# A gated graph network on one core: the first twelve microseconds in another order

## What was changed

Pair 0's features are loaded in two halves, one on each of two queues, and VectorE waits for the second half after two chunks. The first adjacency is loaded ahead of pair 2's features, the second behind the transposes of pair 0, the fourth right behind the third; even and odd ones count on their own semaphores. TensorE does two fewer clock-keeping matmuls, forms the first layer's product and the first two maxima before it transposes w_hh, and layer 1's product before w_hh's maximum. VectorE copies the first layer's transpose before it takes the layer weights' maximum, does the first comparison in two halves between the steps of the scales, and pair 2's statistics behind them. The comparisons of the third and fourth adjacency are cut in two, and the aggregation waits for each half by itself. At the end GpSimd adds the third chunk of the last residual ahead of the last state products and the fourth between them. The counts of `v_done` follow the new order; the waits' names do too.

```diff
         s_x_in = [sem(f"x_in{i}") for i in range(GP)]
+        s_x_half = sem("x_of_pair_0_second_half_in")
         s_x_later = sem("x_later")
-        s_adj_first = sem("adj_first_in")
-        s_adj_in = sem("adj_later_in")
+        s_adj_even = sem("adj_of_pairs_0_2_and_later_in")
+        s_adj_odd = sem("adj_of_pairs_1_and_3_in")
         s_out = [sem(f"out_sent{i}") for i in range(2)]
...
         s_a = sem("a_ready")
+        s_a_half = sem("a_first_half_ready")
         s_agg = sem("agg_done")
...
 
-        IH, WL0, WL, HH, ROWS, MAX, V_0, MAX_HH = range(1, 9)
+        IH, WL0, WL, V_0, MAX, HH, ROWS, V_1, MAX_HH = range(1, 10)
 
         def v_done(l):
 
-            return V_0 if l == 0 else MAX_HH + l
+            return (V_0, V_1)[l] if l < 2 else MAX_HH + l - 1
 
...
 
+        def adj_in_done(q):
+
+            return (s_adj_odd, q // 2 + 1) if q < GP and q % 2 else (s_adj_even, q // 2 + 1 if q < GP else q - 1)
+
         def n_home(k, i):
...
             def load_adj(q, w):
-                wait(sp, s_adj_in, 16 * (q - 1))
                 wait(sp, s_a, before(q))
-                sp.dma_start(adj_in[w][:, :, :], adj_v[q]).then_inc(s_adj_in, 16)
+                sp.dma_start(adj_in[w][:, :, :], adj_v[q]).then_inc(adj_in_done(q)[0], 16)
 
...
                 if k == 0:
-                    load_adj(3, 1)
                     load_x(GP)
...
 
-            load_first_x(0)
+            sp.dma_start(xs[:, 0, 0:2, :], x_v[0, :, 0:2, :]).then_inc(s_x_in[0], 16)
             load_first_x(1)
             sp.dma_start(ih_raw, w_ih.rearrange("(g f) e -> f g e", g=3)).then_inc(s_w_in[0], 16)
             sp.dma_start(w_raw, weight.rearrange("l d e -> d l e")).then_inc(s_w_in[2], 16)
             sp.dma_start(hh_raw, w_hh.rearrange("(g f) e -> f g e", g=3)).then_inc(s_w_in[1], 16)
+            load_adj(0, 0)
             load_first_x(2)
-            sp.dma_start(adj_in[0][:, :, :], adj_v[0]).then_inc(s_adj_first, 16)
-            sp.dma_start(adj_in[1][:, :, :], adj_v[1]).then_inc(s_adj_in, 16)
             for part, ready in enumerate((s_h0hi, s_h0lo)):
                 sp.wait_ge(ready, 1)
                 sp.dma_start_transpose(hT[:, 0, part, :].rearrange("p (c q) -> p c q", c=CH),
                                        hN[:, 0, part, :, :].rearrange("p c d -> p (c d)")).then_inc(s_ht_first, 16)
+            load_adj(1, 1)
             load_first_x(3)
             first_features(1)
             load_adj(2, 0)
+            load_adj(3, 1)
             first_features(2)
...
                 pe.wait_ge(s_ident, 1)
-                keep_clock(12, p_s)
+                keep_clock(10, p_s)
                 pe.wait_ge(s_w_in[0], 16)
...
                 t.then_inc(s_pe_setup, 1)
+                pe.wait_ge(s_ih_copied, 1)
+                pe.wait_ge(s_wl0_copied, 1)
+                layer_weights(0)
+                pe.wait_ge(s_max, 1)
+                for i in range(2):
+                    t = nc.tensor.matmul(p_max[:, i * D:(i + 1) * D], w_max[:, i:i + 1].to_broadcast([128, 128]),
+                                         ident_b[:, :], start=True, stop=True)
+                t.then_inc(s_pe_setup, 1)
                 pe.wait_ge(s_w_in[1], 16)
                 for g in range(3):
                     t = nc.tensor.transpose(p_hn[:, g * D:(g + 1) * D], hh_raw[:, g, :], ident[:, :])
                 t.then_inc(s_pe_setup, 1)
                 pe.wait_ge(s_small_in, 48)
                 nc.tensor.transpose(p_rows, rows[:, :], ident[0:70, 0:70]).then_inc(s_pe_setup, 1)
-                pe.wait_ge(s_max, 1)
-                for i in range(2):
-                    t = nc.tensor.matmul(p_max[:, i * D:(i + 1) * D], w_max[:, i:i + 1].to_broadcast([128, 128]),
-                                         ident_b[:, :], start=True, stop=True)
-                t.then_inc(s_pe_setup, 1)
-                pe.wait_ge(s_ih_copied, 1)
-                pe.wait_ge(s_wl0_copied, 1)
-                layer_weights(0)
+                pe.wait_ge(s_copied, 1)
+                layer_weights(1)
                 pe.wait_ge(s_max, 2)
                 nc.tensor.matmul(p_max_hh, w_max[:, 2:3].to_broadcast([128, 128]), ident_b[:, :],
                                  start=True, stop=True).then_inc(s_pe_setup, 1)
-                pe.wait_ge(s_copied, 1)
-                layer_weights(1)
                 pe.wait_ge(s_copied, 2)
...
                     wait(pe, s_h0lo, pair + 1)
-                    wait(pe, s_a, pair + 1)
+                    if pair < 2:
+                        wait(pe, s_a, pair + 1)
                     if k == 0:
                         pe.wait_ge(s_weights, 1)
                 else:
                     wait(pe, s_hn[w], 16 * (half(a - GP) + 1))
                 wait(pe, s_agglo, a - 1)
                 for b in range(2):
+                    if first(k + 1) and pair >= 2:
+                        if b == 0 and pair < GP:
+                            wait(pe, s_a_half, pair - 1)
+                        else:
+                            wait(pe, s_a, pair + 1)
                     for m in range(4):
...
 
+                act.dma_start(xs[:, 0, 2:4, :], x_v[0, :, 2:4, :]).then_inc(s_x_half, 16)
                 act.wait_ge(s_ones, 1)
...
 
+            def first_adjacency(b):
+
+                return nc.vector.tensor_scalar(A[:, 0, 2 * b:2 * b + 2, :], adj_in[0][:, 2 * b:2 * b + 2, :],
+                                               0.0, S_A, ALU.not_equal, ALU.mult)
+
             def weight_scales():
 
                 dve.wait_ge(s_pe_setup, MAX)
                 chained(nc.vector.tensor_reduce(top[:, 0:2], p_max.rearrange("p (i c) -> p i c", i=2),
                                                 AX.X, ALU.max))
                 mark(nc.vector.tensor_scalar(top[:, 0:1], top[:, 0:1], float(D), top[:, 1:2], ALU.mult, ALU.mult))
-                dve.wait_ge(s_x_in[2], 16)
-                chunk_statistics(2, 0, 0)
                 dve.wait_ge(s_pe_setup, MAX_HH)
                 mark(nc.vector.tensor_reduce(top[:, 2:3], p_max_hh, AX.X, ALU.max))
-                chunk_statistics(2, 0, 1)
+                dve.wait_ge(s_adj_even, 16)
+                first_adjacency(0)
                 settle()
                 mark(nc.vector.tensor_scalar(top[:, 3:4], top[:, 0:1], top[:, 2:3], 2.0 ** 100, ALU.max, ALU.min))
-                chunk_statistics(2, 0, 2)
+                first_adjacency(1).then_inc(s_a, 1)
                 settle()
...
                                         ).then_inc(s_scales, 1)
-                chunk_statistics(2, 0, 3).then_inc(s_stats_own, 1)
+                dve.wait_ge(s_x_in[2], 16)
+                for c in range(CH):
+                    t = chunk_statistics(2, 0, c)
+                t.then_inc(s_stats_own, 1)
                 dve.wait_ge(s_scales, 2)
...
                 for c in range(CH):
+                    if q == 0 and c == 2:
+                        dve.wait_ge(s_x_half, 16)
                     t = chunk_statistics(q, w, c)
...
                 nc.vector.tensor_copy(ihT, p_r[:, 0:G3]).then_inc(s_ih_copied, 1)
+                dve.wait_ge(s_pe_setup, WL0)
+                nc.vector.tensor_copy(wlT[:, 0, :], p_in[:, 0:D]).then_inc(s_wl0_copied, 1)
                 dve.wait_ge(s_w_in[2], 16)
                 nc.vector.tensor_reduce(w_max[:, 1:2], w_raw, AX.XY, ALU.max, apply_absolute_value=True
                                         ).then_inc(s_max, 1)
-                dve.wait_ge(s_pe_setup, WL0)
-                nc.vector.tensor_copy(wlT[:, 0, :], p_in[:, 0:D]).then_inc(s_wl0_copied, 1)
                 dve.wait_ge(s_w_in[1], 16)
                 nc.vector.tensor_reduce(w_max[:, 2:3], hh_and_floor, AX.X, ALU.max, apply_absolute_value=True
                                         ).then_inc(s_max, 1)
                 weight_scales()
-                adjacency_tile(0, 0)
                 dve.wait_ge(s_whi, 1)
...
 
-                if q == 0:
-                    dve.wait_ge(s_adj_first, 16)
-                wait(dve, s_adj_in, 16 * q)
+                loaded, count = adj_in_done(q)
+                dve.wait_ge(loaded, 16 * count)
+                if 2 <= q < GP:
+                    nc.vector.tensor_scalar(A[:, q, 0:2, :], adj_in[w][:, 0:2, :], 0.0, S_A,
+                                            ALU.not_equal, ALU.mult).then_inc(s_a_half, 1)
+                    nc.vector.tensor_scalar(A[:, q, 2:4, :], adj_in[w][:, 2:4, :], 0.0, S_A,
+                                            ALU.not_equal, ALU.mult).then_inc(s_a, 1)
+                    return
                 nc.vector.tensor_scalar(A[:, q, :, :], adj_in[w][:, :, :], 0.0, S_A,
...
 
-            def last_residual(i):
+            def last_residual(c0, c1):
 
                 o, w = LAST_SPLIT, LAST_SPLIT % 2
-                pool.wait_ge(s_ym_last, i + 1)
-                part = y[w][:, i * N:(i + 1) * N]
-                return nc.gpsimd.tensor_tensor(part, part, xs[:, slot(o), 2 * i:2 * i + 2, :]
```

(9 more changed lines are left out.)

## The computation

```python
h = relu(layernorm(x))                    # x: 32 graphs, 256 nodes, 128 features
A = (adj != 0)                            # 32 x 256 x 256
for l in range(5):
    m   = einsum('bnd,de->bne', h, weight[l])
    agg = einsum('bij,bid->bjd', A, m)
    gi, gh = agg @ w_ih.T + b_ih, h @ w_hh.T + b_hh      # three gates each
    r = sigmoid(gi_r + gh_r);  z = sigmoid(gi_z + gh_z)
    n = tanh(gi_n + r * gh_n)
    h = (1 - z) * n + z * h
out = x + h * mask
```

## The kernel as it stood

| | before |
|---|---|
| time, median of 3 | 403.71 us |
| profiled execution | 403.4 us, span 401.6 us |
| granted TensorE clock | 0.999 |
| TensorE / VectorE / ScalarE / GpSimd busy | 98% / 85% / 76% / 68% |
| TensorE busy in 30 to 385 us | 355.00 of 355.00 us |
| chain of waits | PE 95%, DVE 2%, DMA 1% |
| adjacency load, 512 KB, median from issue to landing | 4.3 us over all, 5.6 us in the first 25 us |

### One profiled run, no edit

One profiled execution on the slowest core, in us unless ns is written; L12 is line 12 of the kernel. 1 busy time (PEld: TensorE's weight loads), 2 busy tenths in 40 slices (PEclk: granted clock), 3 DMA queues, 4 the chain that ended last, 5 costly groups with the idle time before them and its releaser, 6 DMA issues.

```text
span 401.6 us, 6747 instructions
## 1 busy us (share of the span) xinstructions
PE 394.6 (98%) x2165; PEld 214.7 (53%) x2165; DVE 343.3 (85%) x639; ACT 307.1 (76%) x498; POOL 273.0 (68%) x248
## 2 busy tenths in 40 slices
PE   7999999999999999999999999999999999999995
PEld 7545555555555555555555555555555555555553
DVE  6988988888998888988988889889899778787876
ACT  4988879797877787878877687878787667776664
POOL 4697666767677577678768768676867745455644
PEclk9999999999999999999999999999999999999999
DMA  7676472636344847556453739273642443342243
GB/s 237 154 157 143 59 167 54 158 58 154 74 59 90 168 84 158 103 108 132 104 80 81 175 60 179 59 158 62 149 80 53 99 86 54 78 56 53 52 80 104
DMA packets 125183, 42.35 MB, mean 105 GB/s; under 512 B 99094, under 2 KB 125148, under 8 KB 125148
## 3 DMA queue, kind: packets, MB, share of 16 engines
q1 hardware_dynamic: 124528, 41.63, 50.4%
q10 hardware_dynamic: 620, 0.30, 0.3%
HBM read 13.34 MB, written 4.19 MB: 44 GB/s over the span
## 4 chain that ended last, share of the span: by engine, by line
PE 95%; DVE 2%; DMA 1%; SPq 0%; issue 0%; DVEq 0%
PE p_agg L440 17%; PE p_r L459 9%; PE p_z L461 8%; PE p_r L461 8%; PE p_z L460 8%; PE p_r L460 8%; PE p_z L459 8%; PE p_in L461 4%; PE p_hn L460 4%; PE p_in L460 4%; PE p_hn L461 4%; PE p_hn L459 4%; PE p_in L459 4%; DMA h<-in_L_gnn_w_hh 1%; DVE ru L933 0%
## 5 line engine op out<-in xcount | busy, mean ns | idle before, releaser
L1068 POOL TENSOR_TENSOR hT<-h,hT 128x512 f16<-128x512 f32 x77 | 89.0, 1156 | 108.5 <-ACT hT L660 108.4
L1078 POOL TENSOR_TENSOR zh<-z,h 128x512 f32<-128x512 f32 (+1 forms) x81 | 112.2, 1385 | 4.0 <-ACT z L654 3.3
L440 PE MATMUL p_agg<-A,hN 128*128 128x256 f16 x640 | 82.9, 273 | 0.4 <-issue 0.3
L572 ACT ACTIVATE agg<-p_agg 128x512 f16<-128x512 f32 x80 | 47.7, 597 | 38.1 <-PE p_agg L440 37.3
L440 PEld LDWEIGHTS p_agg<-A,hN 128*128 128x128 f16 x640 | 62.5, 98 | 25.3 <-issue 1.6
L933 DVE TENSOR_TENSOR ru<-ru,p_in 128x512 f32<-128x512 f32 (+1 forms) x81 | 55.1, 682 | 23.4 <-PE p_in L461 23.2
L654 ACT ACTIVATE z<-p_z,bias_rz,scales 128x512 f32<-128x512 f32 x79 | 61.4, 777 | 10.3 <-PE p_z L461 10.3
L647 ACT ACTIVATE ru<-p_r,bias_rz,scales 128x512 f32<-128x512 f32 x80 | 60.8, 760 | 1.8 <-PE p_r L461 1.8
L979 DVE SCALAR_TENSOR_TENSOR ru<-p_hn,bias_hn,ru 128x512 f32<-128x512 f32 x80 | 59.3, 742 | 0.5 <-ACT ru L647 0.5
L899 DVE TENSOR_TENSOR agg<-p_agg,agg 128x512 f16<-128x512 f32 x80 | 54.5, 681 | 0.0
L610 ACT ACTIVATE p_s<-ru,bias,scales 128x512 f32<-128x512 f32 (+1 forms) x49 | 37.9, 773 | 17.0 <-DVE ru L933 16.8
(11 more groups left out here) (150 smaller groups left out, 764.6 us busy)
## 6 DMA issues: line engine op xcount, KB each, us to landing
adj_in<-in_adj SPq DMA_DIRECT2D x16, 512.0 KB, 4.3
xs<-in_x SPq DMA_DIRECT2D x16, 256.0 KB, 4.4
out<-adj_in SPq DMA_DIRECT2D x14, 256.0 KB, 2.5
hN<-hT SPq DMA_TRANSPOSE x77, 3.1
h<-in_L_gnn_weight SPq DMA_DIRECT2D x1, 320.0 KB, 4.8
hT<-hN SPq DMA_TRANSPOSE x17, 3.1
out<-h SPq DMA_DIRECT2D x2, 128.0 KB, 2.7
out<-adj_in ACTq DMA_DIRECT2D x1, 256.0 KB, 3.0
```

The source lines that it names most:

```text
L440: t = nc.tensor.matmul(p_agg[w][:, b * N:(b + 1) * N], hN[:, pair, part, 2 * b + hf, :], A[:, pair, 2 * b + hf, :], start=(m == 0), stop=( ...
L1068: nc.gpsimd.tensor_tensor(hT[:, pair, 1, :], h[:, pair, :], hT[:, pair, 0, :], ALU.subtract).then_inc(s_lo, 1)
L1078: nc.gpsimd.tensor_tensor(zh[k % 2][:, cols], z[k % 2][:, cols], h[:, slot(k), cols], ALU.mult).then_inc(s_zh, 1)
```

## Measured

The edit hardly moved the run time (+0.34%).

The changed kernel takes 405.04 us (median of 8 runs, 404.9 to 405.15) against 403.70 us before (8 runs, 403.3 to 403.83). The ratio is 1.0034, 95% interval 1.0025 to 1.0043: 1.3 us slower, outside the predicted 402.4 to 404.3 us.

The account below looks back on a forecast made before the run. TensorE, 98% busy, was taken to set the time, so only its stream's earlier start, a hole or the end counts. Head -0.3, second adjacency +0.3, fourth -0.3, tail -0.1 give -0.4 us: 403.3 us, range 402.4 to 404.3.

Parts of the forecast that it names:

- The cut of the fourth comparison: Fourth adjacency's comparison in two: aggregation begins 0.34 us sooner, covering the 0.28 us hole before it; -0.3 us in the sum.
- VectorE was to start about 0.3 us sooner: At the kernel's start: pair 0's features in two halves on two queues bring VectorE's first statistics forward from 3.79 us.
- The first layer's product: In the head: about 0.7 us of product moves into TensorE's 0.46 us wait for w_hh, worth up to 0.4 us.
- The scales: In the head: w_hh's maximum after layer 1's product makes scales and the first gates' weights about 0.4 us later.
- head start: Gain from VectorE's earlier start and the moved first layer's product, mostly eaten by later scales; head -0.3 us in the sum.
- The second adjacency: Early steps: load issued by about 11.99 us lands at 15.2 to 16.0, wanted at 15.15; costs 0 to 0.8, likeliest 0.3 us.
- first candidate's sum: Stands behind the second adjacency's comparison; TensorE already waited 0.18 us for it, so lateness goes straight into the stream.
- The tail: At the end: the last split result's store no longer stands just ahead of the last ones; worth 0.1 us.
- On the other side: Second adjacency lands near 16.2 us, VectorE a microsecond late for first gates: 404.6 us; chance of over 0.2% slower 0.15.

Follow-up runs that it names:

- the new head alone: Kernel before with the new loads, pair 0's halves and new TensorE and VectorE order up to the first steps, comparisons whole, old tail: 404.03 us.

## Afterwards

### Why the change made the kernel slower, and where the prediction failed

The main cause is the cut of the third and fourth adjacency comparisons. With these two comparisons whole again and the rest of the change kept, the kernel took 403.37 us, 0.22 below the 403.59 of the kernel before on the same chip, while the changed kernel stood 1.34 above; with the cut alone put into the kernel before it took 404.41, 0.82 above. The other parts are smaller and of both signs: the new head alone 404.03 against 403.45 (+0.58, with an interval that reaches down to 0.0), the tail alone 403.08 against 403.45 (-0.37). The three taken alone add up to 1.03 of the 1.34 us. The cut costs more within the change: there the fourth adjacency is loaded early and its comparison would otherwise have been in time. In the traces the cuts delay TensorE by 0.69 and 0.27 us in the kernel before, by 0.69 and 0.70 us in the changed one (against the same kernel with whole comparisons). Head and tail together are -0.22 us in the run with whole comparisons and +0.21 as a sum of the two taken alone, which intervals of about 0.4 us either way do not tell apart.

Point by point:

- **The cut of the fourth comparison was to let its aggregation begin half a comparison (0.34 us) sooner and cover a hole of 0.28 us. Wrong, and the step that failed; the cut of the third had no term at all.** The prediction took half of 0.68 us, the duration of the second adjacency's comparison, at a time when GpSimd was idle. At the third and fourth GpSimd is at work. There the whole third comparison took 1.66 us and ended 0.55 us after GpSimd's operation; its halves took 1.40 and 1.48 us, and each ended 0.28 or 0.29 us after a GpSimd operation, not the same one. Two instructions pay two such waits, and the GpSimd operation in between is one of 1.27 us at the third and of 1.16 us at the fourth when nothing holds it up. The second half held TensorE for 0.72 us at the third aggregation and 0.38 us at the fourth. The hole came from the fourth adjacency's load, for which VectorE had waited 0.90 us; the earlier load alone closed it. The Trainium skill, "SBUF — State Buffer", section "Who interferes with whom", says that a `tensor_scalar` in a mode that uses both ports shares a pair of ports with GpSimd and that one of the two blocks for the other's whole instruction. The trace agrees: durations jump by an entire operation and do not stretch in proportion. Which mode the comparison runs in, and so that the ports are the reason, no run tests by itself.
- **VectorE was to start about 0.3 us sooner. Right:** 3.46 us in place of 3.79. The Trainium skill, "DMA: Bandwidth & Descriptors", section "Issuing engines are not separate DMA queues", says that a second issuing engine saves only the time of issue. Here the half that VectorE awaits first was issued at 0.74 us as before, so the 0.33 us are not a saved issue: 128 KB landed 2.7 us after the issue, where 256 KB took 3.0.
- **The first layer's product was to fill TensorE's 0.46 us wait for w_hh, worth up to 0.4 us. Not gained.** That wait is in one of the three traces with the head of before. The first aggregation started 0.15 us sooner in the changed kernel, but 0.14 to 0.46 us later in the three other traces with the new order, and the first gates then waited 0.18 us for the weights' low parts in all four.
- **The scales were to come about 0.4 us later, which eats most of the head start. Right in kind, too small:** the first scale came at 11.82 us in place of 11.05, 0.77 us late, and at 12.11 to 12.42 in the other three traces with the new order. VectorE had lost 0.41 us waiting for TensorE's first transpose of the layer weights and 0.47 us for w_hh's maximum, and the half comparisons took 0.42 us each, where 0.34 had been reckoned. TensorE's first product with the aggregated sums was 0.45 us late instead of early. What the prediction did not see is that the new order ties the scale to that transpose: it comes 4.30 to 4.36 us behind it in all four traces, while with the old order it came at 10.94 to 11.07 us though the transpose started anywhere from 7.26 to 7.96.
- **The second adjacency was to land at 15.2 to 16.0 us, with VectorE waiting for it. Wrong thing awaited:** VectorE reached that comparison at 15.93 us and did not wait. It waited 0.48 us for pair 3's features, which stand behind that load, and only where it was not later still: with the same loads and the comparisons whole it reached them at 17.13 us without a wait. With the second adjacency loaded early again this wait vanished, but the time fell only to 404.87 us. The forecast that lateness goes straight into the first candidate's sum was right: TensorE waited 0.58 us there in place of 0.18. For the head with this load the prediction had zero (-0.3 and +0.3); the new head alone, which also has the fourth adjacency's early load, measured +0.58.
- **The tail was to bring 0.1 us. Right in sign, too small:** alone it brought 0.37 us. The store of 256 KB was issued 1.14 us sooner and was out of the way of the last ones; the end took 3.55 us after VectorE's last result instead of 4.16.
- **On the other side the time was to be 404.6 us, since VectorE is a microsecond late for the first gates.** VectorE was 1.35 us late there (17.74 to 19.09), but not from the second adjacency landing late; and without the cuts, with that same lateness (19.12), the time was 403.37 us, new tail included. That the measured time lies near this figure is luck.

What stays open is how the head's 0.58 us divide among the loads and the order. With TensorE's and VectorE's old order and the new loads the kernel took 404.73 us but VectorE waited 0.70 us for pair 2's features, and with the second adjacency early it took 404.87; both differ from 405.04 by less than the intervals of about 0.4 us either way. Nor was the part of the two clock-keeping matmuls that were left out tested by itself: TensorE's three transposes of w_ih took 0.49 to 0.55 us in the three traces that have them and 0.55 to 0.90 us in the five that do not, with the granted clock at 1.00 in all, and they come ahead of the layer weights' transpose.

### What to carry to other kernels

Before an instruction is cut in two to release a consumer earlier, read its duration where it stands, not where it is shortest. If it is longer beside another engine's work than alone, and ends a fixed time after that engine's instructions, the two take turns: the cut then buys one more turn for the other engine, and the second half ends later than the whole did. A hole in front of a consumer is first traced to what was late there, here a load and not the length of the comparison. A load or a store moved out of the way of the last ones is worth a look even when it is not itself awaited, and the order of loads and the order of their use should be changed together or not at all.

### What the runs showed of the hardware

- A comparison of 128x512 elements, fp32 to fp16, takes 0.42 us with GpSimd idle and 1.06 to 1.49 us with GpSimd at work, ending 0.28 to 0.29 us after GpSimd's operation; one of 128x1024 takes 0.68 us alone, and 0.97 to 1.67 us with GpSimd at work, ending 0.54 or 0.55 us after one.
- The waiting is mutual: GpSimd's product of 1.27 us showed 1.73 us beside the whole comparison and 1.45 us beside a half. Of two halves in a row the second did not go ahead of a GpSimd operation that was already waiting, in all eight pairs seen (two in each of the four traces that have the cut).
- VectorE's `scalar_tensor_tensor` and `tensor_tensor` operations with one input in PSUM kept their 0.67 to 0.69 us next to GpSimd's operations in the same stretch.
